# Weights behind the small tables, two sets of pair products without a flush, and zeros products before the second set

**Profile.** How to read it: one execution, slowest core, us unless ns; L and a number is a source line. 1 busy time by engine, 2 the same in 40 slices (tenths; PEclk the granted TensorE clock), 3 DMA queues, 4 the chain that set the end, 5 groups by cost and what they waited for, 6 DMA issues and landing times.

```text
span 102.4 us, 1146 instructions; the slowest of 8 cores (99.2 to 102.4 us)
## 1 busy us (share of the span) xinstructions
PE 72.3 (71%) x427; PEld 55.6 (54%) x427; DVE 52.1 (51%) x80; ACT 35.7 (35%) x68; POOL 42.7 (42%) x50
## 2 busy tenths in 40 slices
PE   5977601779780000009599999999599999999992
PEld 2367501657340000008277877886267778999980
DVE  5594997560760000022279689946998685000132
ACT  5160031540910000013354576369974554000030
POOL 0000077877887777300085678829990000000000
PEclk9999995555998555555555999999999999999999
DMA  2999910000000000009999400000000000000000
GB/s 42 160 217 336 342 36 6 6 6 6 6 10 6 6 6 6 3 3 312 288 352 384 204 0 0 0 3 6 0 0 0 0 0 0 6 0 0 0 0 0
DMA packets 1719, 7.08 MB, mean 69 GB/s; under 512 B 593, under 2 KB 1074, under 8 KB 1458
## 3 DMA queue, kind: packets, MB, share of 16 engines
q1 hardware_dynamic: 866, 6.76, 21.2%
q0 software_dynamic: 704, 0.18, 2.0%
q10 hardware_dynamic: 144, 0.07, 0.3%
HBM read 7.01 MB, written 0.00 MB: 68 GB/s over the span
## 4 chain that ended last, share of the span: by engine, by line
PE 42%; POOL 22%; issue 11%; DMA 10%; DVE 8%; ACT 4%; SPq 1%; POOLq 0%
POOL raw L276 21%; PE x_ps L455 9%; DMA small_sb<-small_tables 6%; PE sum_ps L337 5%; PE x_ps L358 4%; DMA raw<-table,ids_sb 4%; DVE sq_l L643 4%; PE x_ps L361 4%; PE x_ps L359 3%; PE tr_ps L404 3%; DVE sq_h L640 3%; PE tr_ps L322 2%; PE sum_ps L307 2%; PE tr_ps L378 2%; PE sum_ps L468 2%
## 5 line engine op out<-in xcount | busy, mean ns | idle before, releaser
L276 POOL DMA_INDIRECT raw<-table,ids_sb x22 | 22.7, 1034 | 18.7 <-PE x_ps L307 12.3
L281 POOL CAST sq_h<-sq 128x512 fp32r<-128x512 f32 x24 | 19.7, 829 | 15.1 <-ACT sq L498 14.8
L643 DVE TENSOR_TENSOR sq_l<-sq,sq_h 128x512 fp32r<-128x512 f32 x24 | 20.5, 900 | 5.1 <-POOL sq_h L281 5.0
L498 ACT ACTIVATE sq<-sum_ps 128x512 f32<-128x512 f32 x28 | 16.4, 597 | 14.0 <-PE sum_ps L337 14.0
L322 PE MATMUL tr_ps<-ident_r,emb 128*66 128x128 f32 (+1 forms) x32 | 5.2, 335 | 21.4 <-ACT emb L487 20.9
L322 PEld LDWEIGHTS tr_ps<-ident_r,emb 128*66 128x66 f32 (+1 forms) x32 | 4.5, 218 | 22.4 <-ACT emb L487 21.5
L337 PE MATMUL sum_ps<-et,pairs_sb 78*128 78x512 f32 (+1 forms) x28 | 13.2, 491 | 2.4 <-DVE et L627 0.9
L361 PE MATMUL x_ps<-sq_l,w0h 128*128 128x512 f32 x24 | 10.6, 440 | 0.1
L358 PE MATMUL x_ps<-sq_h,w0h 128*128 128x512 f32 x24 | 10.5, 436 | 0.1
L359 PE MATMUL x_ps<-sq_h,w0l 128*128 128x512 f32 x24 | 10.0, 418 | 0.0
L621 DVE TENSOR_TENSOR emb<-raw,emb 128x272 fp32r<-128x272 f32 (+1 forms) x2 | 1.0, 483 | 16.0 <-ACT emb L487 16.0
(11 more groups left out here) (86 smaller groups left out, 99.7 us busy)
## 6 DMA issues: line engine op xcount, KB each, us to landing
top_in<-top_pack SPq DMA_DIRECT2D x1, 3844.0 KB, 15.1
w_in<-w_pack SPq DMA_DIRECT2D x1, 1500.5 KB, 11.4
small_sb<-small_tables SPq DMA_DIRECT2D x1, 496.0 KB, 6.6
small_sb<-small_tables SPq DMA_DIRECT2D x1, 480.0 KB, 7.6
raw<-table,ids_sb POOLq DMA_INDIRECT x22, 2.3
small_sb<-small_tables SPq DMA_DIRECT2D x1, 256.0 KB, 4.1
consts_sb<-consts ACTq DMA_DIRECT2D x1, 72.5 KB, 2.4
ids_sb<-ids SPq DMA_DIRECT2D x1, 19.5 KB, 2.5
```

Of the source, the lines that this page charges most:

```text
L276: nc.gpsimd.indirect_dma_start(raw[:, f, :], None, tables[f - SMALL], bass.IndirectOffsetOnAxis(ids_sb[:, f:f + 1], 0)).then_inc(gathered[ ...
L281: nc.gpsimd.tensor_copy(sq_h[u % RING][:, :], sq[u % RING][:, :]).then_inc(high_pool, 1)
L498: nc.scalar.activation(sq[u % RING][:, :], sum_ps[u % 2][:, :], ACT.Square).then_inc(squared, 1)
L643: nc.vector.tensor_tensor(sq_l[u % RING][:, :], sq[u % RING][:, :], sq_h[u % RING][:, :].bitcast(F32), ALU.subtract).then_inc(low_ready, 1)
```

**Timings so far.**

| what | before |
|---|---|
| time, median of 3 | 104.34 us (103.85 to 108.02) |
| the profiled execution's own time | 104.26 us |
| span of its slowest core (core 2) | 102.4 us (all cores 99.2 to 102.4) |
| TensorE busy | 72.3 us, 71% |
| VectorE, ScalarE, GpSimd busy | 52.1, 35.7, 42.7 us |
| chain that ended last, by engine | PE 42%, POOL 22%, issue 11%, DMA 10%, DVE 8%, ACT 4% |

**Reference program.**

```python
# 39 tables of 1000 to 125000 rows x 16; ids (1024, 39); W0 (128, 39*39); W1 (128, 128*39)
e = jnp.stack([tbl_0[ids[:, 0]], ..., tbl_38[ids[:, 38]]], axis=1)      # (1024, 39, 16)
x = e; outs = []
for W in (W0, W1):
    last = x.shape[1]
    inter = (x[:, :, None, :] * e[:, None, :, :]).reshape(B, last * F, D)
    x = jnp.einsum('bid,hi->bhd', inter, W)
    outs.append(x.sum(axis=-1))
z = jnp.concatenate(outs, axis=-1)
h = jnp.concatenate([z, dense_ctx], axis=1)
h = jnp.maximum(h @ W_top1 + b_top1, 0.0)       # 272 -> 512
h = jnp.maximum(h @ W_top2 + b_top2, 0.0)       # 512 -> 256
y = h @ W_top3                                  # 256 -> 1
```

**Change tried.** The load of the first layer's weights waits until the three loads of the small tables have landed. TensorE does not finish the units of phase 0 before it transposes phase 1: units 1 to 3 run between the first units of phase 1. The four STACK units are spread among full units instead of standing behind chunk 4. The embeddings of phase 1 are split in two parts, 20 fields and then 2. Before phase 1's transposes TensorE waits for 18 gathers to be counted by `gather_begun` and does 10 products of zeros (128x512, bf16). The correction products come after the third `pair_sums` instead of the first; the `ecols` products come after the third unit of phase 1, and their evictions on ScalarE every second unit.

```diff
@@ -28,17 +28,21 @@
 PICKS = ((0, 4, 8), (4, 8, 8), (8, 11, 10), (11, 14, 10), (14, 17, 10))
 PICK_LO = [lo for first, last, lo in PICKS for _ in range(first, last)]
 SMALL_AT = [D * sum(PICK_LO[:t]) for t in range(SMALL + 1)]
-SMALL_PARTS = ((0, 4), (4, 11), (11, SMALL))
 KEPT = 3
 HIS = BANK // B
 HI_BANKS = -(-SMALL // HIS)
 DVE_HIS = 3
 
+SMALL_PARTS = ((0, 4), (4, 11), (11, SMALL))
+
 
 ARRIVED = (SMALL, FIELDS)
 PHASES = len(ARRIVED)
 PHASE_CHUNKS = ((0,), (1, 2, 3, 4, 5, 6))
 CHUNKS = 7
+
+PARTS = ((0, ARRIVED[0]), (ARRIVED[0], FIELDS - 2), (FIELDS - 2, FIELDS))
+PART_OF = (0, 2)
 
 SQUARES = CHUNKS - 1
 
@@ -51,19 +55,21 @@
 PIECES = COLS // BANK
 
 
-UNITS = [(p, c, q) for p in range(PHASES) for c in PHASE_CHUNKS[p] for q in range(PIECES)]
+UNITS = [(p, c, q) for p in range(PHASES) for c in PHASE_CHUNKS[p] if c != STACK for q in range(PIECES)]
+for q in range(PIECES):
+    UNITS.insert(UNITS.index((PHASES - 1, 2, PIECES - 1)) + 1 + 4 * q, (PHASES - 1, STACK, q))
 FIRST_OF = [min(u for u, unit in enumerate(UNITS) if unit[0] == p) for p in range(PHASES)]
 LAST_PHASE = FIRST_OF[PHASES - 1]
 LAST_OF = [UNITS.index((PHASES - 1, CHUNKS - 1, q)) for q in range(PIECES)]
 
-FLUSHED = {FIRST_OF[p]: p for p in range(1, PHASES)}
+TURNED = {FIRST_OF[p]: p for p in range(1, PHASES)}
 LEAD = 3
 RING = 6
 FIX_AFTER = 2
 
 POOL_HIGH = LAST_PHASE
-ECOLS_AT = LAST_OF[0] - 6
-EDIAG_AT = ECOLS_AT + 1
+ECOLS_AT = LAST_PHASE + 2
+EDIAG_AT, EDIAG_EVERY = ECOLS_AT + 1, 2
 
 BLOCK_B = P // D
 BLOCKS = BANK // P
@@ -76,7 +82,7 @@
 FE = FIELDS + 1
 JOIN = FE
 KT1, MT1, MT2 = 3, HID1 // P, HID2 // P
-WARM_UPS = 8
+WARM_UPS, WARM_UPS_LATE, WARM_FROM = 8, 10, 18
 
 
 PAIR_COLS = CHUNKS * P + JOIN
@@ -177,7 +183,8 @@
         small_loaded = [sem(f"small_loaded{n}") for n in range(len(SMALL_PARTS))]
         w0_loaded = sem("w0_loaded")
         top_loaded = sem("top_loaded")
-        gathered = [sem(f"gathered{p}") for p in range(PHASES)]
+        gathered = [sem(f"gathered{n}") for n in range(len(PARTS))]
+        gather_begun = sem("gather_begun")
         zeros_ready = sem("zeros_ready")
         ident_ready = sem("ident_ready")
         digits = sem("digits")
@@ -233,13 +240,9 @@
             return (hi_hot[:, fields, :].rearrange("p t b -> p (t b)"),
                     hi_ps[n][:, 0:(fields.stop - fields.start) * B])
 
-        def arrived(p):
-
-            return slice(ARRIVED[p - 1] if p else 0, ARRIVED[p])
-
-        def gathers(p):
-
-            return range(max(arrived(p).start, SMALL), arrived(p).stop)
+        def gathers(n):
+
+            return range(max(PARTS[n][0], SMALL), PARTS[n][1])
 
         def et_group(p, k):
             rows = ROWS[p]
@@ -260,8 +263,10 @@
             for n, (first, last) in enumerate(SMALL_PARTS):
                 part = slice(SMALL_AT[first], SMALL_AT[last])
                 sp.dma_start(small_sb[:, part], small_tables[:, part]).then_inc(small_loaded[n], 16)
+            for loaded in small_loaded:
+                sp.wait_ge(loaded, 16)
             sp.dma_start(w0_in[:, :], w0_pack).then_inc(w0_loaded, 16)
-            sp.wait_ge(gathered[PHASES - 1], 16 * len(gathers(PHASES - 1)))
+            sp.wait_ge(gathered[-1], 16 * len(gathers(len(PARTS) - 1)))
             sp.dma_start(top_in[:, :], top_pack).then_inc(top_loaded, 16)
             sp.wait_ge(y_ready, 1)
             sp.dma_start(out.rearrange("b o -> o b"), y[:, :]).then_inc(y_stored, 16)
@@ -271,11 +276,12 @@
         def _(pool):
             pool.wait_ge(ids_loaded, 16)
             pool.wait_ge(pick_full, len(PICKS))
-            for p in range(PHASES):
-                for f in gathers(p):
+            for n in range(len(PARTS)):
+                for f in gathers(n):
                     nc.gpsimd.indirect_dma_start(raw[:, f, :], None, tables[f - SMALL],
-                                                 bass.IndirectOffsetOnAxis(ids_sb[:, f:f + 1], 0)
-                                                 ).then_inc(gathered[p], 16)
+                                                 bass.IndirectOffsetOnAxis(ids_sb[:, f:f + 1], 0),
+                                                 engine_sem=gather_begun
+                                                 ).then_inc(gathered[n], 16)
             for u in range(POOL_HIGH, len(UNITS)):
                 pool.wait_ge(squared, u + 1)
                 nc.gpsimd.tensor_copy(sq_h[u % RING][:, :], sq[u % RING][:, :]).then_inc(high_pool, 1)
@@ -284,7 +290,7 @@
         def _(pe):
             def warm_up(times):
                 for _ in range(times):
-                    nc.tensor.matmul(sum_ps[1][:, :], zeros[:, 0:P], zeros[:, :], start=True, stop=True)
+                    nc.tensor.matmul(tr_ps[1][:, :], zeros[:, 0:P], zeros[:, :], start=True, stop=True)
 
             def small_lookup():
                 pe.wait_ge(ident_ready, 1)
@@ -311,8 +317,8 @@
 
             def turn(p, k):
 
-                pe.wait_ge(emb_high, p + 1)
-                pe.wait_ge(emb_low, p + 1)
+                pe.wait_ge(emb_high, PART_OF[p] + 1)
+                pe.wait_ge(emb_low, PART_OF[p] + 1)
                 if p == 0:
                     pe.wait_ge(ident_ready, 2)
                 at = p * GROUPS + k
@@ -414,17 +420,16 @@
             for k in range(GROUPS):
                 turn(0, k)
             for u in range(len(UNITS)):
-                if u in FLUSHED:
-                    for before in range(u - LEAD, u):
-                        unit(before)
+                if u in TURNED:
+                    pe.wait_ge(gather_begun, WARM_FROM)
+                    warm_up(WARM_UPS_LATE)
                     for k in range(GROUPS):
-                        turn(FLUSHED[u], k)
+                        turn(TURNED[u], k)
                 pair_sums(u)
-                flushed = any(first - LEAD <= u - LEAD < first for first in FLUSHED)
-                if u >= LEAD and not flushed:
+                if u == LEAD - 1:
+                    corrections()
+                if u >= LEAD:
                     unit(u - LEAD)
-                if u == 0:
-                    corrections()
                 if u == ECOLS_AT:
                     ecols()
             unit(LAST_OF[1])
@@ -477,13 +482,13 @@
 
         @block.scalar
         def _(act):
-            def emb_split(p):
-                act.wait_ge(gathered[p], 16 * len(gathers(p)))
-                if p == 0:
+            def emb_split(n):
+                act.wait_ge(gathered[n], 16 * len(gathers(n)))
+                if n == 0:
                     act.wait_ge(small_ready, len(PICKS))
                 else:
-                    act.wait_ge(tr_full, p * GROUPS)
-                fields = arrived(p)
+                    act.wait_ge(tr_full, GROUPS)
+                fields = slice(*PARTS[n])
                 nc.scalar.copy(emb_parts[:, 0, fields, :], raw[:, fields, :]).then_inc(emb_high, 1)
 
             def et_out(p, k):
@@ -535,20 +540,21 @@
             act.wait_ge(w0_sum, 1)
             nc.scalar.copy(w0h[:, 0:SQUARES, :], w0[:, 0:SQUARES, :]).then_inc(w0_high, 1)
             for u in range(len(UNITS)):
-                if u in FLUSHED:
+                if u in TURNED:
                     if on_act(u - 1):
                         high(u - 1)
-                    emb_split(FLUSHED[u])
-                    et_out(FLUSHED[u], 0)
-                    et_out(FLUSHED[u], 2)
+                    emb_split(1)
+                    emb_split(2)
+                    et_out(TURNED[u], 0)
+                    et_out(TURNED[u], 2)
                 square(u)
-                if 0 < u <= POOL_HIGH and u not in FLUSHED and on_act(u - 1):
+                if 0 < u < POOL_HIGH and u not in TURNED and on_act(u - 1):
                     high(u - 1)
                 if u == FIX_AFTER + 1:
                     act.wait_ge(w0_fixed, 1)
                     nc.scalar.copy(w0h[:, SQUARES, :], w0[:, SQUARES, :]).then_inc(w0_high, 1)
-                if EDIAG_AT <= u < EDIAG_AT + 2 * QUAD:
-                    ediag_out(u - EDIAG_AT)
+                if u >= EDIAG_AT and (u - EDIAG_AT) % EDIAG_EVERY == 0 and (u - EDIAG_AT) // EDIAG_EVERY < 2 * QUAD:
+                    ediag_out((u - EDIAG_AT) // EDIAG_EVERY)
             x1_out(0)
             x1_out(1)
             x1_out(2)
@@ -612,12 +618,12 @@
                                                 picked.rearrange("p (t l d) -> p t d l", l=rows, d=D), AX.X, ALU.add
                                                 ).then_inc(small_ready, 1)
 
-            def emb_split(p):
-                dve.wait_ge(gathered[p], 16 * len(gathers(p)))
-                if p == 0:
+            def emb_split(n):
+                dve.wait_ge(gathered[n], 16 * len(gathers(n)))
+                if n == 0:
                     dve.wait_ge(small_ready, len(PICKS))
-                dve.wait_ge(emb_high, p + 1)
-                fields = arrived(p)
+                dve.wait_ge(emb_high, n + 1)
+                fields = slice(*PARTS[n])
```

(11 more changed lines are left out.)

**Effect.** The edit cost 3.6% of the run time.

| what | before | changed |
|---|---|---|
| time, median | 106.18 us of 4 (103.85 to 108.23) | 108.17 us of 4 (107.27 to 110.66) |
| the profiled execution's own time | 104.26 us | 107.93 us |
| spans of its cores 0 to 7, us | 100.6, 100.6, 102.4, 99.2, 100.8, 100.3, 100.5, 101.0 | 102.4, 106.1, 102.5, 105.0, 102.0, 98.8, 101.9, 99.6 |
| TensorE, VectorE, ScalarE, GpSimd busy | 72.3, 52.1, 35.7, 42.7 us | 76.9, 52.3, 36.1, 44.3 us |

The changed kernel is slower by a ratio of 1.036 (95% interval 1.022 to 1.051), which leaves out executions far above the fastest of their kernel, those of the kernel before at 108.02 and 108.23 us among them; over all executions the medians lie 1.9% apart. Two of its cores stand apart: core 1 at 106.1 us and core 3 at 105.0 us. The other six lie at 98.8 to 102.5 us, about where all eight lay before.

What follows compares the result with a forecast made beforehand. Two things in series were taken to set the end: GpSimd's 22 gathers, then phase 1, where TensorE hardly stops. Gains of 0.8 + 0.6 + 2.2 and 0.3 make 3.9 us, giving 100.3 us, range 98.2 to 102.4.

Steps and rivals of the forecast that it cites:

- phase 0 has over 10 us of slack: Weights' load held back: weights arrive later, but phase 0 was said to have over 10 us to spare before 44 us.
- Earlier gathers: Before the gathers: lookup's products stood 0.93 us for the second small table load; holding the weights back wins about 0.8 us.
- The last split with two fields only: Hand-over from gathers' landing to first transpose: 2 fields in the last split cut 1.2 us to 0.6, winning 0.6.
- Warmer transposes: Phase 1's transposes after the zeros products: 0.3 us gain; if the clock held through them, 98.5 us in all.
- The second set's stage: Phase 1 from its first pair sum: missing flush, spread STACK units and spread evictions together gain 2.2 us.
- the nine products left over from the first set: Start of phase 1: phase 0 products taking 2 us at full clock, near 4 at half, fill TensorE's 1.3 us hole.
- bring the clock up sooner: Phase 1 on TensorE: kept busy from the first sum, its clock rises some 2 us sooner after the start, winning 1 us.
- a cap on the gain: Phase 1: VectorE's 0.98 us a remainder sets the pace once TensorE's waits for VectorE are gone, bounding the gain.
- Its way to slower: Phase 1: TensorE stays at half clock with nine added products, VectorE's pace eats the rest; 106.5 us, slower at chance 0.03.
- The spread of the stacked units: Phase 1: STACK units and evictions spread out remove TensorE's later waits for VectorE, about 2 us.

**Why the prediction was wrong.**

It said faster, 100.3 us (its 3.9 us off 104.3 make 100.4); the changed kernel took 108.2 and was slower by 3.6%, or by 1.9% with every execution counted.

**The main cause: a core on which TensorE's semaphore increments are held back.** In the profile of the changed kernel, correction products and a pair sum that ended by 30.3 us on core 1 were seen by VectorE and ScalarE only at 44.1 us, 3.2 us after the last gather had landed. From that landing to the copy of the output this core took 63.3 us, core 3 likewise 61.9, and the six undisturbed cores, those without such late increments, a median of 56.9. The metric is the slowest core, so one such core sets the time. All 11 executions of the changed kernel, in two series, had a core of 104.5 us or more; of 40 of the kernel before, timed beside it and its variants, 19 had. Beside each other on one chip it was 7 of 7 against 4 of 11, a split that chance alone would give about once in a hundred. The count is a rough one: in two of the 19 (108.69 and 108.76 us) the long cores were for the most part ones with a low granted clock, down to 0.73, and not shown to have late increments. The prediction had no term for this: in the profile before, all eight cores looked alike, and a wait in the long idle time before the second set of fields was taken for slack ("phase 0 has over 10 us of slack"). The slack is there in work, but the work is finished before it only if its semaphores arrive.

What holds the increments back is not shown, nor which part of the change makes it more frequent. Counting the gathers on a semaphore of its own, put alone into the kernel before, gave 6 of 6 executions in one series and 2 of 6 in another. Holding back the weights alone gave 7 of 8, where the kernel before beside it had 6 of 11. Over all kernels run, those with the weights held back had it in 27 of 31 executions and the others in 36 of 65; but they were timed in different series, between which the kernel before itself went from 2 of 7 to 7 of 11. That is a suspicion against the held-back weights, not a finding.

The recording of the traces is a rival that no run tests. In each of the 11 profiles one die's cores miss records of gather landings (67 to 223 of 352 are there) and the other die's have all 352. All 12 cores with a correction held back by over 10 us are on the die with missing records, and they are among the poorest of it (67 to 97 of 352). Two profiles, that of the kernel before among them, have such a die and no such core, so missing records are not enough for it.

**Without such a core the change gains nothing either.** On the quieter die of one chip the median core took 100.4 us in the changed kernel and 100.7 before; in the first profiles an undisturbed core took 56.9 us from landing to output, against 56.2 before. Term by term, on undisturbed cores:

- Earlier gathers, 0.8 us forecast: mis-sized, because it was read from one core. The lookup's products waited 0.9 us for their table on two cores of the kernel before, 0.2 and 0.5 us on two others and not at all on four; in the changed kernel six of the eight cores still wait, 0.2 to 1.0 us. The median first gather came at 12.4 us instead of 12.6, and the time from it to the landing differed by more than that (31.0 us against 30.3). Nothing was left in this profile.
- The last split with two fields only, 0.6 us forecast: right. From landing to first transpose 1.19 us became 0.59.
- Warmer transposes through the ten products of zeros before them, 0.3 us forecast: nothing. From the first transpose to the first pair sum it was 3.80 us in both kernels. The zeros products begin at half clock; on core 5 the clock rises as they end and is back at half soon after the transposes begin (columns: stretch, its length, then busy us and instructions of TensorE, its weight loads, VectorE, ScalarE and GpSimd, then granted clock, DMA share, GB/s):

```profile
34.50:39.00 4.50, 4.07 (x10) 1.21 (x8) 0.49 (x1) 0.46 (x1) 3.69 (x4) 0.58 0.08 7
39.00:41.00 2.00, 0.00 (x0) 0.00 (x1) 0.19 (x1) 0.22 (x1) 0.08 (x1) 1.00 0.04 4
41.00:43.00 2.00, 1.82 (x12) 1.68 (x12) 0.60 (x1) 0.58 (x1) 0.00 (x0) 0.67 0.90 246
43.00:45.00 2.00, 1.17 (x8) 0.93 (x7) 0.78 (x2) 0.58 (x1) 0.00 (x0) 0.50 1.11 477
```

- The second set's stage, 2.2 us gain forecast: a loss of 1.3 us. From its first pair sum to the last remainder on VectorE it took 29.0 us instead of 27.7. This is the step that failed.

**Why the stage became longer.** The prediction did its sum on TensorE: the nine products left over from the first set fill a hole of 1.3 us at the start and bring the clock up sooner. Both happened, though the hole was smaller (four pair sums at 0.43 us stood in its 2.5 us, which leaves 0.8): on core 5 the clock rose 3.7 us after the first pair sum instead of 6.7. But the stage is not TensorE's once it runs. A unit's remainder on VectorE takes 0.69 us alone and its rounding on GpSimd 0.61; when both engines are full a unit passes every 1.02 us (three remainders in 3.02 us, then one in 0.98), whereas TensorE needs 0.94. In the changed kernel's stage, from 20 to 28 us after its start, VectorE and GpSimd were busy for 7.9 and 8.0 of 8 us and TensorE for 7.4. So what counts is how early VectorE is fed, and the hole at the start was TensorE racing ahead with four pair sums in 2.0 us to feed it. With a leftover unit behind each, the second and third pair sum came 1.8 and 3.6 us after the first, and with the second layer's column products (`ecols`) moved to the start of the stage the fourth came at 6.2 us. VectorE had done 5.2 us of work after 12 us instead of 7.9, and at one unit a microsecond it made up only part of that: core 5's stage took 28.8 us instead of 27.7. Over five kernels, core 5 each time, less work of VectorE in the first 12 us goes by and large with a longer stage (work, length): 5.0 us and 30.2, 5.2 and 28.8, 6.2 and 28.9, 7.9 and 27.7, 8.8 and 27.2. The prediction named this pace and only used it as a cap on the gain.

Its way to slower, 106.5 us at a chance of 0.03, was half right: VectorE's pace did rule, but the clock rose sooner and not later, and the stage lost 1.3 us. That 106.5 lies near the 108.2 measured is luck, since the held-back increments made the rest.

The Trainium skill, SBUF — State Buffer, section "SBUF: two separate sides", says that VectorE with two SBUF inputs and GpSimd take a shared pair of ports by an exclusive lock for a whole instruction. The trace agrees that they hold each other up (a remainder's 0.69 us becomes 0.98 to 1.01), though less than fully: 0.69 and 0.61 in turn would be 1.30 us a unit, and 1.02 was measured.

The two hold-ups had to be undone together. With the first set's units finished before the second set again, and that alone, the stage took 30.0 us, because the column products then ran at half clock (3.4 us instead of 1.9); with the column products late again alone it took 28.9; with both put back (and the weights loaded at once and no count or zeros products) 27.4 us. That last kernel, which keeps the spread units and the split in parts, is the one version that gained: 55.2 us from landing to output against 56.2 before, and median cores 1.4 to 1.7 us shorter than those of the kernel before beside it. The spread of the stacked units, for which about 2 us were forecast, is within the 0.3 us by which that stage differs from the one before. Its slowest core was still often a disturbed one, in 5 of 7 executions.

**What to carry to other kernels.**

When a pipeline of several engines starts, ask which engine sets the pace once all are full, and judge every change of the start by when that engine gets its first inputs; filling an idle feeder with other work can cost more than the idle time. Where the metric is the slowest of many cores, read the spans of all cores over several executions of the kernel before, and give the disturbance that they show a term and a chance of its own. An experiment on such a kernel is read from undisturbed cores, stage by stage, beside the kernel before in the same series.

**What the runs showed of the hardware.**

- TensorE's semaphore increments can arrive 14 us late while TensorE itself goes on: three of them, due by 31 us, were recorded between 44.09 and 44.17 us. Another engine's increments on the same core were not late: VectorE's remainder that ended at 28.98 us is recorded at 28.99. Nine of the 11 profiles have it, on 12 cores, each time on one die only; it began while GpSimd's gathers ran, and the correction followed 2.2 to 6.8 us after the last had landed. The kernel before shows the same long spans (110.5 us on core 1 in one execution where its other cores had 99.4 to 103.2).
- Its frequency changes between series on the same chip: 2 of 7 executions of the kernel before had a core of 104.5 us or more, then 7 of 11.
- A trace with held-back increments also misses records: 67 of the 320 landings of the first 20 gathers are there on core 1, all 320 on cores 4 to 7. Core 0 misses most as well (95 of 320 are there) and was not held back. The held-back cores of all profiles are on the die with missing records; which of the two brings the other, or whether both have one cause, is open.
- Sixteen products of 78x40 at half clock took 3.44 us, at full clock 1.86 us.
